# Eight down inputs, X loaded by quarters, output adds between scans, and a shared last out projection

## What was changed

Four more input buffers for `dn` and `ot` lie in `acc`, `xpre` and `xc`, which are free once chunk 3's x projection has ended. `X` is loaded by quarters of the model width (all 512 tokens of 512 columns) instead of quarters of the tokens, and the first unit on a new `X` waits for each quarter by itself; the first load stays as it was. The last chunk's down groups take in `ot` parts 0 to 5, so eight `ot` units are left behind the scans. Of chunk 0's z tiles 4 instead of 16 are in the front. Ten instead of all twelve early weight casts go ahead of the first `X`. The output adds stand between the second and the third scan of a round, y is finished one slot later, `dl` and `sg` get a third buffer, and the loads of B and C are issued by SyncE instead of GpSimd.

```diff
-NPR = 4
+NPR = 8
...
-    parts = ([("dn", k) for k in range(8)] if dn else []) + ([("ot", k) for k in range(8)] if ot else [])
+    parts = ([("dn", k) for k in range(8)] if dn else []) + [("ot", k) for k in ot]
...
-    pre += [(s, Unit("z", 0, 2 * (s - 16) + i)) for s in range(16, 24) for i in range(2)]
+    pre += [(s, Unit("z", 0, s - 16)) for s in range(16, 20)]
...
+    every, last = range(8), (6, 7)
...
-    for i in range(22):
-        fill += [Unit("z", 0, 16 + i)] if i < 16 else []
-        fill += [Unit("dt", 0, 10 + i)]
+    for i in range(28):
+        fill.append(Unit("z", 0, 4 + i))
+        fill += [Unit("dt", 0, 10 + i)] if i < 22 else []
...
-    fill += down_out(2, True) + down_out(3, False)
+    fill += down_out(2, every) + down_out(3, range(6))
...
-        tail += group_units(NC - 1, eg, False, True)
+        tail += group_units(NC - 1, eg, False, last)
...
+        pr_buf = [PR[:, i, :, :] for i in range(4)]
+        for flat in (accb[:, 0:2048], accb[:, 2048:4096], xpreb[:, 0:2048]):
+            pr_buf.append(flat.rearrange("p (a b) -> p a b", b=T))
+        pr_buf.append(xc[:])
...
-            def load_x(src, tok0, i):
+            def load_x(src, tok0, kq):
+                e.dma_start_transpose(out=X[:, 4 * kq:4 * kq + 4, :],
+                                      in_=src[tok0:tok0 + T, kq * 512:(kq + 1) * 512]).then_inc(x_ld[kq], 16)
+
+            def load_x_rows(i):
                 e.dma_start_transpose(out=X[:, :, i * 128:(i + 1) * 128],
-                                      in_=src[tok0 + i * 128:tok0 + (i + 1) * 128, :]).then_inc(x_ld, 16)
+                                      in_=xnd[i * 128:(i + 1) * 128, :]).then_inc(x_ld[i], 16)
...
+            def wait_x(u, k):
+
+                if u.xload == 0 and k == 0:
+                    for i in range(4):
+                        e.wait_ge(x_ld[i], 16)
+                elif u.xload and k % 4 == 0:
+                    e.wait_ge(x_ld[k // 4], 16 * (u.xload + 1))
...
+                scan(0)
+                scan(1)
                 for u in groups_ended(s - 1):
                     e.wait_ge(w_done, u.seq + 1)
...
-                if q >= 6 and (q - 6) % 4 == 0 and (q - 6) // 4 < NC * KDI:
-                    ty = (q - 6) // 4
+                scan(2)
+                scan(3)
+                if q >= 7 and (q - 7) % 4 == 0 and (q - 7) // 4 < NC * KDI:
+                    ty = (q - 7) // 4
...
             for u in kinds["x"][:NE]:
+                if u.early == 10:
+                    for i in range(4):
+                        e.wait_ge(x_ld[i], 16)
                 e.dma_start(out=wv(u), in_=win[u.i]).then_inc(we_ld[u.early], 16)
```

More of the change, by code:

```diff
@@ L76, in down_out @@
         return [x for eg in range(4) for x in group_units(c, eg, True, out)]
+    every, last = range(8), (6, 7)
     fill = []
-    for i in range(22):
-        fill += [Unit("z", 0, 16 + i)] if i < 16 else []
-        fill += [Unit("dt", 0, 10 + i)]
+    for i in range(28):
+        fill.append(Unit("z", 0, 4 + i))
+        fill += [Unit("dt", 0, 10 + i)] if i < 22 else []
     fill += in_proj(1) + gate_up(0, 1) + in_proj(2) + gate_up(1, 2) + in_proj(3)
-    fill += down_out(0, True) + gate_up(2, 3) + down_out(1, True) + gate_up(3, None)
-    fill += down_out(2, True) + down_out(3, False)
+    fill += down_out(0, every) + gate_up(2, 3) + down_out(1, every) + gate_up(3, None)
+    fill += down_out(2, every) + down_out(3, range(6))
     tail = []
     for eg in range(4):
-        tail += group_units(NC - 1, eg, False, True)
+        tail += group_units(NC - 1, eg, False, last)
     order, seen_n, bank_of, nw, nr, npr = [], {}, {}, 0, 0, 0
@@ L130, in put @@
                 pool = 6
-            need = {"x": 1, "z": 1, "dt": 1, "gu": 2}.get(u.kind, 4 if u.part == 0 and group_banks is None else 0)
+            need = {"x": 1, "z": 1, "dt": 1, "gu": 2}.get(u.kind, 4 if group_banks is None else 0)
             if need:
@@ L145, in put @@
                 for i in range(2 if u.kind == "dn" else 1):
+                    if 4 <= npr + i < NPR and s < x_last[NC - 1] + 5:
+                        ok = False
                     if npr + i >= NPR and s < pr_slots[npr + i - NPR] + 1:
@@ L236, in make_plan @@
     for t in range(NC * KDI):
-        y_slot[(t // KDI, t % KDI)] = NPRE + 4 * t + 6
+        y_slot[(t // KDI, t % KDI)] = NPRE + 4 * t + 7
     for s, u in pre:
@@ L352, in build_program @@
         u, k = pr_unit[pr]
-        at = pr_unit[pr - NPR][0].slot + 1 if pr >= NPR else stage_slot[-1] + 1
+        at = pr_unit[pr - NPR][0].slot + 1 if pr >= NPR else (stage_slot[-1] if pr < 4 else x_last[NC - 1] + 4) + 1
         if u.kind == "dn":
@@ L356, in build_program @@
         else:
-            at = max(at, NPRE + 4 * (KDI * u.c + 4 * u.part + 3) + 6 + 1)
+            at = max(at, NPRE + 4 * (KDI * u.c + 4 * u.part + 3) + 7 + 1)
         assert at <= u.slot, (pr, u.kind, u.c, u.slot, at)
@@ L392, in build_program @@
         xn_st, xq_st = sems("xn_st", 2), sems("xq_st", 2)
-        x_ld = sem("x_ld")
+        x_ld = sems("x_ld", 4)
         w_hw, w_cast, w_st = sems("w_hw", NW), sems("w_cast", NW), sems("w_st", NW)
@@ L401, in build_program @@
         bc_st = sem("bc_st")
-        xc_st, zs_st, dl_st = sems("xc_st", 4), sems("zs_st", 3), sems("dl_st", 2)
+        xc_st, zs_st, dl_st = sems("xc_st", 4), sems("zs_st", 3), sems("dl_st", 3)
         p_st, y_st = sems("p_st", 3), sems("y_st", 2)
@@ L424, in build_program @@
         W = sb("W", [128, NW * 2048], BF16)
-        PR = sb("PR", [128, NPR, 4, T], BF16)
+        PR = sb("PR", [128, 4, 4, T], BF16)
         dA = sb("dA", [128, 8, T], F32)
@@ L438, in build_program @@
         rl = sb("rl", [128, 2, T], BF16)
-        dl = sb("dl", [128, 2, T], BF16)
-        sg = sb("sg", [128, 2, T], BF16)
+        dl = sb("dl", [128, 3, T], BF16)
+        sg = sb("sg", [128, 3, T], BF16)
         po = sb("po", [128, 3, T], BF16)
@@ L489, in build_program @@
         pieces_pr = [PR[:, i, :, :].rearrange("p a b -> p (a b)") for i in range(4)]
+        accb = acc[:].rearrange("p a b -> p (a b)").bitcast(BF16)
+        xpreb = xpre[:].rearrange("p a b -> p (a b)").bitcast(BF16)
+        pr_buf = [PR[:, i, :, :] for i in range(4)]
+        for flat in (accb[:, 0:2048], accb[:, 2048:4096], xpreb[:, 0:2048]):
+            pr_buf.append(flat.rearrange("p (a b) -> p a b", b=T))
+        pr_buf.append(xc[:])
         ev8 = ev[:].rearrange("p a b -> p (a b)").bitcast(FP8)
@@ L505, in out_src @@
                 return xcol[:, i, cols], outT[:, i, cols]
-            if u.kind == "dn":
+            if u.part == 5:
                 return xcol[:, i, cols], par[:, i, :]
@@ L551, in _, with load_bc @@
         def _(e):
-            def load_x(src, tok0, i):
+            def load_x(src, tok0, kq):
+                e.dma_start_transpose(out=X[:, 4 * kq:4 * kq + 4, :],
+                                      in_=src[tok0:tok0 + T, kq * 512:(kq + 1) * 512]).then_inc(x_ld[kq], 16)
+            def load_x_rows(i):
                 e.dma_start_transpose(out=X[:, :, i * 128:(i + 1) * 128],
-                                      in_=src[tok0 + i * 128:tok0 + (i + 1) * 128, :]).then_inc(x_ld, 16)
+                                      in_=xnd[i * 128:(i + 1) * 128, :]).then_inc(x_ld[i], 16)
+            def load_bc(c, g):
+                e.wait_ge(bc_st, 16 * (c + 1))
+                e.dma_start(out=Bt[:, 4 * g:4 * g + 4, :],
+                            in_=bcd[c, 4 * g:4 * g + 4, :].partition_broadcast(128)).then_inc(bc_ld[g], 16)
+                e.dma_start(out=Ct[:, 4 * g:4 * g + 4, :],
+                            in_=bcd[c, 16 + 4 * g:20 + 4 * g, :].partition_broadcast(128)).then_inc(bc_ld[g], 16)
             def load_tokens(tt):
@@ L581, in _ @@
                     e.wait_ge(xn_st[(tt - 1) % 2], 16 * ((tt - 1) // 2 + 1))
-                    load_x(xnd, 0, tt - 1)
+                    load_x_rows(tt - 1)
                     store_xq(tt - 1)
             e.wait_ge(xn_st[1], 32)
-            load_x(xnd, 0, 3)
+            load_x_rows(3)
             store_xq(3)
@@ L625, in _ @@
                         e.dma_start(out=wv8(u), in_=wd_s[u.i, u.part]).then_inc(w_hw[u.place % NW], 16)
+                q = s - NPRE
+                if s == x_last[0] + 5:
+                    e.wait_ge(w_done, NE)
+                    for g in range(4):
+                        load_bc(0, g)
+                if q >= 2 and q - 2 < NQ - 128 and ((q - 2) // 4) % KDI == KDI - 1:
+                    k = q - 2
+                    e.wait_ge(hc_ok, k + 1)
+                    load_bc(k // 128 + 1, k % 4)
                 for u in wx_at[s]:
@@ L645, in _ @@
                         e.wait_ge(stg_ok, n_stage)
+                    if 4 <= pr < NPR:
+                        e.wait_ge(xs_ok, KDI * NC)
+                        e.wait_ge(xp_mm, KDI * NC)
+                        for x in range(4):
+                            e.wait_ge(xc_st[x], 16 * (KDI * NC // 4))
```

(46 more changed lines are left out.)

## What the kernel has to compute

```python
xn = layernorm(x)
# Mamba
x_, z = split(xn @ in_proj_w.T)
x_ = silu(causal_conv4(x_) + conv_b)
dt_lo, B, C = split(x_ @ x_proj_w.T)            # 128, 16, 16
delta = softplus(dt_lo @ dt_proj_w.T + dt_proj_b)
h[t] = h[t-1] * exp(delta[t] * A) + delta[t] * B[t] * x_[t]   # 16 states per channel
y[t] = sum(h[t] * C[t]) + x_[t] * D
a = (y * silu(z)) @ out_proj_w.T
# feed-forward
xq = quant8(rms_norm(xn))
f = (silu(xq @ sign(W_g).T) * (xq @ sign(W_u).T)) @ sign(W_d).T
return x + a + f
```

## Where the time went without the edit

| what | value |
|---|---|
| median of three runs | 5951.86 us |
| the profiled execution | 5925.76 us, span 5924.1 us on the slowest core |
| spans of the eight cores | 5889.8 to 5924.1 us |
| TensorE products (PE) | 4791.8 us, 81% of the span |
| weight loads (PEld, beside PE) | 2069.6 us, 35% |
| VectorE (DVE) | 4994.9 us, 84% |
| ScalarE (ACT) | 3035.1 us, 51% |
| GpSimd (POOL) | 722.8 us, 12% |
| moved by DMA | 1048.98 MB, mean 177 GB/s |
| chain that ended last, by engine | PE 41%, DVE 22%, issue 13%, ACT 11%, DMA 8% |

### One profiled run, no edit

The page is one execution under the profiler, slowest core; times in us unless marked ns, Lnnn a source line. Parts: engine busy times, 40 slices in busy tenths (PEclk is TensorE's granted clock), DMA queues, the critical chain, the costliest instruction groups (busy, mean ns, idle before and its releaser), DMA issues.

```text
span 5924.1 us, 73190 instructions; the slowest of 8 cores (5889.8 to 5924.1 us)
## 1 busy us (share of the span) xinstructions
PE 4791.8 (81%) x20864; PEld 2069.6 (35%) x20864; DVE 4994.9 (84%) x4486; ACT 3035.1 (51%) x4726; POOL 722.8 (12%) x1339
## 2 busy tenths in 40 slices
PE   1656796777868689989877889998889999888886
PEld 0222332333323233433333334443334444333332
DVE  3637997999979989989998999998888999887860
ACT  2756666888856666767632345663223554222210
POOL 0122121111111111111101001110000000000000
PEclk9878898898989899999988999999999999999998
DMA  9697886787877645566578863235665333665656
GB/s 187 155 225 185 203 211 146 171 172 167 174 157 209 195 129 146 139 154 188 196 209 229 237 198 100 99 103 167 233 217 186 99 99 126 218 227 203 214 200 209
DMA packets 397912, 1048.98 MB, mean 177 GB/s; under 512 B 146224, under 2 KB 146352, under 8 KB 395376
## 3 DMA queue, kind: packets, MB, share of 16 engines
q1 hardware_dynamic: 293072, 685.20, 36.4%
q0 software_dynamic: 104448, 359.09, 27.3%
HBM read 958.25 MB, written 241.57 MB: 203 GB/s over the span
## 4 chain that ended last, share of the span: by engine, by line
PE 41%; DVE 22%; issue 13%; ACT 11%; DMA 8%; SPq 3%; DVEq 1%; POOL 0%; ACTq 0%; POOLq 0%
PE pb L700 16%; DVE h L864 16%; PE pb L717 14%; PE pb L731 6%; ACT dA L963 4%; PE pb L760 3%; SPq L553 2%; PE pb L693 2%; DVE dbx L838 2%; DMA PR<-psp 2%; DVE acc L887 2%; DMA PR<-ysp 2%; ACT W L1011 1%; DMA PR<-wgu 1%; ACT L1054 1%
## 5 line engine op out<-in xcount | busy, mean ns | idle before, releaser
L864 DVE TENSOR_TENSOR_SCAN h<-dA,hcar,dbx 128x512 f32<-128x512 f32 x2048 | 2460.2, 1263 | 3.8 <-ACT dA L963 3.6
L700 PE MATMUL pb<-X,W 128*128 128x512 bf16 x8192 | 1871.8, 389 | 296.0 <-DVE po L901 138.5
L963 ACT ACTIVATE dA<-sin,a_sb 128x512 f32<-128x512 bf16 x2048 | 1306.3, 709 | 8.9 <-DMA sin<-sind 8.5
L850 DVE TENSOR_TENSOR hc<-h,Ct 128x2048 bf16<-128x2048 f32 x512 | 1169.8, 2285 | 148.7 <-PE pb L760 148.5
L700 PEld LDWEIGHTS pb<-X,W 128*128 128x128 fp8e4 x8192 | 811.0, 100 | 1340.5 <-issue 440.2
L693 PE MATMUL pb<-X,W 128*128 128x512 bf16 x3904 | 941.9, 399 | 234.6 <-ACT zs L1027 98.5
L717 PE MATMUL pb<-PR,W 128*128 128x512 bf16 x4096 | 949.2, 392 | 202.0 <-DMA PR<-psp 106.7
L953 ACT ACTIVATE hcar<-h 128x4 f32<-128x4 f32 x512 | 106.7, 208 | 1545.3 <-DVE h L864 1542.9
L717 PEld LDWEIGHTS pb<-PR,W 128*128 128x128 fp8e4 x4096 | 408.9, 100 | 726.9 <-issue 277.3
L693 PEld LDWEIGHTS pb<-X,W 128*128 128x128 bf16 x3904 | 387.8, 102 | 753.2 <-issue 361.0
L838 DVE TENSOR_TENSOR dbx<-dx,Bt 128x2048 bf16<-128x2048 bf16 x512 | 621.4, 1214 | 31.8 <-DMA Ct<-bcd 31.7
(11 more groups left out here) (96 smaller groups left out, 2261.7 us busy)
## 6 DMA issues: line engine op xcount, KB each, us to landing
PR<-psp SPq DMA_DIRECT2D x256, 512.0 KB, 6.7
W<-wgu_s SPq DMA_DIRECT2D x192, 512.0 KB, 4.1
W<-win_b SPq DMA_DIRECT2D x160, 512.0 KB, 6.8
PR<-wgu POOLq DMA_DIRECT2D x128, 512.0 KB, 9.1
W<-wd_s SPq DMA_DIRECT2D x128, 512.0 KB, 4.7
PR<-ysp SPq DMA_DIRECT2D x128, 512.0 KB, 6.8
sin<-sind POOLq DMA_DIRECT2D x128, 384.0 KB, 5.5
W<-wo_b SPq DMA_DIRECT2D x96, 512.0 KB, 4.0
```

The source lines that it names most:

```text
L700: mm = e.matmul(pb[u.banks[g]][:], lhsT=wv8(u)[:, g * 2048 + k * 128:g * 2048 + (k + 1) * 128], rhs=X[:, k, :], start=k == 0, stop=k == KD ...
L850: e.tensor_tensor(hc[:, k % 3, :, :], h[:, k % 2, :, :], Ct[:, 4 * gk:4 * gk + 4, :], ALU.mult).then_inc(hc_ok, 1)
L864: e.tensor_tensor_scan(h[:, q % 2, n, :], dA[:, (q % 2) * 4 + n, :], dbx[:, q % 2, n, :], hcar[:, j, 4 * g + n:4 * g + n + 1], ALU.mult, A ...
L963: e.activation(dA[:, (k % 2) * 4 + n, :], sin[:, t % 3, 0, :], AF.Exp, scale=a_sb[:, t % KDI, 4 * g + n:4 * g + n + 1]).then_inc(exp_ok, 1)
```

## Forecast, written ahead of the run

VectorE's scans and TensorE's products were taken to share the limit from about 500 us, transfers to bind the front. Terms -105 + 60 - 70 - 60 - 45 + 20 = -200 us gave 5750 us, range 5640 to 5870.

## On the chip

The changed kernel ran in 5643.06 to 5856.39 us, median 5729.65 us over four executions. The profiled execution took 5646.51 us, with a span of 5644.9 us; the kernel before had 5925.76 and 5924.1.

The account below looks back on a forecast made before the run.

Parts of the forecast that it names:

- the inputs: In down and out products, eight input buffers instead of four take 70 us off 167 us of input waits.
- the shared tail: Behind the last scan, moving 24 of 32 last out-projection tiles before it takes 105 us off the end.
- the z tiles: Twelve z tiles fewer before the first scan give 45 us; 20 us come back in the scan stages.
- X by quarters: At loads of X, quarters take 60 us of the remaining 130 us of waits.
- the front: Before the first scan: bound by transfers, DMA share 0.89 from 250 to 500 us; fewer z tiles give 45 us.
- The 24 tiles moved: Moved out-projection tiles cost 93 us of products before the last scan, of which 60 us show.
- the first load's 123.4 stays: In the waits for X, 189.7 and 64.2 us, the first load's 123.4 us is not reduced.

## Looking back

### Why the prediction was right, and which term was mis-sized

The forecast was 5750 us, a gain of 200, with a range of 5640 to 5870. The median of the changed kernel, 5729.65 us, lies near it by chance: the four executions took 5643.06, 5646.51, 5812.79 and 5856.39 us, and none is near 5730. The two that are compared, 5643.06 and 5646.51 us, lie at the lower end of the range; the ratio of 0.948 is a gain of about 310 us, and the two profiled spans are 279 apart. The direction was right, and so were the two parts that measured largest, the inputs and the shared tail. The sizes were not: the inputs brought more than twice their price, the z tiles nothing, and X by quarters at most part of its price, while the front gained by a part that had no price. That the sum stayed in the range is in part luck, since these errors have both signs.

**The main cause is the eight input buffers.** In the kernel before, this one part alone brought 167 of the 283 us between the spans (5908.0 to 5740.8, medians of four cores). The changed kernel lost 185 us with four inputs (5624.7 to 5809.7). With six it stayed within 13 us of the span with eight (5637.2), and in rounds 320 to 512, where most of the waits for these inputs had stood, within 2 (1846.4 against 1848.0). The prediction gave this part 70 us of the 167 us of waits that it counted, "since a product released early partly meets VectorE". That term was mis-sized. In rounds 320 to 512 TensorE waited 139.3 us for these inputs in the kernel before, and with eight inputs alone the waits were gone and the rounds 150 us shorter (1945.8 to 1795.4): the waits counted in full. Behind the last scan another 18 us went (182.5 to 164.5). VectorE did not fill them, as it waited in the same rounds itself. The waits of both in the kernel before (L717 is the down products, L731 the out products, L760 the sums of y, and L850 writes `hc`, which they read; us in total, times, longest):

```profile
PE pb L717 <- DMA PR<-psp: 100.6, 18, 9.2
PE pb L731 <- DMA PR<-ysp: 38.7, 10, 6.5
DVE hc L850 <- PE pb L760: 136.9, 16, 11.9
```

The last of these with eight inputs alone:

```profile
DVE hc L864 <- PE pb L774: 19.8, 8, 5.9
```

The sums of y are TensorE work that stands behind the stalled products in its program. So a late input was paid by both engines at once, and taking it away set both free.

What made the inputs late is seen in the kernel before at 4070 us. TensorE's rows in order of time (start, duration, products, and the idle time before them with its releaser):

```profile
4070.30 7.07 PE L717 MATMUL pb<-PR,W 128*128 128x512 bf16 x32
4077.21 1.03 PE L760 MATMUL pb<-hc,ident 128*128 128x512 bf16 x4
4078.07 7.07 PE L717 MATMUL pb<-PR,W 128*128 128x512 bf16 x32
4092.95 8.52 PE L717 MATMUL pb<-PR,W 128*128 128x512 bf16 x32 [7.81 <-DMA PR<-psp]
4101.31 1.03 PE L760 MATMUL pb<-hc,ident 128*128 128x512 bf16 x4
```

SyncE's issues of transfers in the same stretch:

```profile
4070.36 0.89 SPq L651 DMA_DIRECT2D PR<-psp  x2
4077.51 8.09 SPq L621 DMA_DIRECT2D W<-wo_b  x2
4085.85 1.82 SPq L651 DMA_DIRECT2D PR<-psp  x3
```

And SyncE's own waits from 4069 to 4090 us:

```profile
SPq L534 <- PE pb L717: 18.7, 3, 7.3
```

The tile that starts at 4092.95 needs a buffer that the first half of the tile of 4070.30 had released at about 4074. Its load was issued at 4085.85 and landed seven microseconds later. Ahead of it in SyncE's program stands a load of weights, and that one waited 7.3 us for TensorE to end the tile of 4078.07 and so free a buffer of the weights' ring. (The row of 8.09 us holds two such issues of 0.32 us each and the wait between them.) So the input could not be asked for before the tile ahead of its own was done. Setting beside each load of the trace the products that used its buffer last and those that need it next gives, from round 256 on, in us:

| input buffers | from release to the end of the products ahead of the next use, lower quartile and median | from release to landing, median and 90% |
|---|---|---|
| four (before) | 11.2, 12.1 | 10.4, 16.7 |
| six (changed kernel) | 19.0, 19.0 | 11.5, 18.3 |
| eight (changed kernel) | 26.8, 26.8 | 11.1, 16.9 |

What a load needs is about the same in all three. Four buffers give little more than the median load takes, so the slow ones stop TensorE; six already give more than nine loads in ten take. The Trainium skill ("Trainium Kernel Development and Optimization", section "Best Practices") advises double buffering, to overlap transfers with computing. Four buffers are just that, two down tiles of two loads each, and here the trace shows that two tiles are not enough where the load waits its turn in the program of the engine that issues it.

**The waits also cost clock.** After the 7.81 us stop above, the tile took 8.52 us for 32 products, those around it 7.07. Its first eight:

```profile
4092.95 3.33 PE L717 MATMUL pb<-PR,W 128*128 128x512 bf16 x8 [7.81 <-DMA PR<-psp]
```

That is 0.42 us each against 0.22 in the tiles beside it, the lower of the clock's two levels (1.2 and 2.4 GHz); the granted clock is 0.56 from 4092.95 to 4096.30 us, and 1.00 from 4078 to 4085 and from 4096.30 to 4101.50. In the last 64 rounds the granted clock is 0.94 in the kernel before, 0.92 in the changed kernel with four inputs, and 0.98 in the kernel before with eight; TensorE's busy time for nearly the same work falls with it, from 600.4 to 583.1 us, and by 8.5 us more in rounds 320 to 448 (1163.9 to 1155.3). The prediction had no term for that, and it is 26 us of busy time, which is part of the 150 us above. The Trainium skill ("TensorE: Matmul & The Clock Gate", section "HAM oscillation — how this bites in real kernels") says that a wait for the next slice of data can throttle the engine, so that the next tile starts cold; the 8.52 us tile agrees with it.

**The shared tail** was priced at 105 us off the end; 100 was measured with the 32 out tiles put back behind the scans (168.4 to 68.2 us). The 24 tiles moved were expected to show 60 us in the scans and showed 20 in rounds 320 to 512 and at most 30 in all. Here the parts are tied: with four inputs the tiles did cost 63 us in rounds 320 to 512, as forecast, and only the room that the inputs made hid them. In all the shared tail is worth 71 us, the second largest part.

**X by quarters** was priced at 60 us and its waits fell by 16, from 130.5 to 114.1. The longest single wait for a quantized X is 32.7 us, against 32.6 before. In four of the seven reloads, in either kernel, more than half of the time from the first issue to the last landing is over when the first part has landed: in the changed kernel the four loads of one X that were issued from 1972.8 us on landed at 1992.9, 1994.6, 1996.7 and 1999.1. To start on the first quarter is then worth the last 6 us of 26. What those waits are worth to the span was not tried by itself; rounds 0 to 320, which hold six of the seven reloads of X, got no shorter (3322.5 and 3324.0 us). But they took in z tiles that had stood in the front; with these in front again they took 3298.0 us, 25 less than before, so that X and the other small parts can have brought something there, and not 60 us.

**The front** was priced at 45 us less, with 20 given back for the twelve z tiles. It got 67 us shorter, but the z tiles gained the kernel nothing: with 16 z tiles in front again the front was 31 us longer and the scans 46 us shorter, so that the 20 given back were too few, and the span was within 10 us (5614.4 against 5624.7). The rest of the front's gain, 36 us, goes with a first product at 96 instead of 122 us, which the prediction had written off as "the first load's 123.4 stays". The first part of that X landed 21 us after its issue instead of 47, which fits the two casts that no longer go ahead of it. The prediction named no price for the casts held back, and none was measured by itself.

Adding up from the kernel before: 5908.0 to 5740.8 us with eight inputs, to 5695.4 with all else but the shared tail, to 5624.7 with it; that is 167, 45 and 71 us. Not settled: with eight inputs and 32 out tiles in the tail, rounds 320 to 512 take 33 us more in the changed kernel than in the kernel before (1828.5 against 1795.4). The moved z tiles account for some 20 (1848.0 against 1828.2 with 16 in front); the output adds between the scans and the later y were not tried. The traces show no gain by the adds: with 32 out tiles in the tail and eight inputs, the down products waited 30.6 us for them in these rounds with the adds between the scans and 29.8 with the adds ahead of the scans.

### What to carry to other kernels

Where two engines run in step, a wait on one is not hidden by the other's high busy share: look in that stage for what the second engine waits for, and if it is work that stands behind the stalled product in program order, count the wait in full. Size a ring of inputs by the time from a buffer's release to the landing of its next load, with the issuing engine's delay in it, and not by the median landing; here 18 us at 90% against 6.7. Work moved from an exposed end under a loop is hidden by the room that there is in the loop, so make that room first.

### What was not expected of the hardware

The granted clock followed the waits in a kernel that keeps TensorE busy 86% of the last 64 rounds: 0.94 with 96 us in which it was idle, 0.98 with 21 once the inputs came in time, so that the waits cost a second time as slower products. And cutting the transposing loads of X by 512 columns instead of 128 tokens brought their landing no nearer: over the seven reloads the first of four landed 5 to 16 us after the first issue before and 6 to 20 us after the change, the last 14 to 46 and 16 to 30 us.
